# Expert-layer token selection as two 64-row products with four groups each, and a new instruction order on all engines

## The chip, the cores and the metric

One core of one Trainium2 chip runs the whole program in one launch. The metric is device time in microseconds (us), the median of several runs; lower is better.

## The reference, cut to what matters

A Perceiver-like block over 16 sequences of 64 tokens with width 256: differential cross-attention to 256 context rows, two self-attention layers (the second with a 64-token window, which at 64 tokens is the causal mask), and a sparse expert layer. Only the expert layer is changed in what it computes with. Its tokens stand in groups of 16; each of 64 slots (16 experts times 4) picks in each group the token with the largest logit:

```
grouped = x.reshape(x.shape[:-2] + (-1, ne, d))
logits = jnp.einsum('...btd,des->...btes', grouped, controller) + tie
perm = (logits == jnp.max(logits, axis=-3, keepdims=True))
```

The picked token rows go through a small two-layer network of their slot (64 hidden units, ReLU), and the results are added back to the rows that they came from.

## The kernel before, in words

The 1024 token rows are eight tiles of 128 rows (two sequences each). Five stages run as a software pipeline: keys, maxima and queries of the cross-attention (tile t0), its scores and values (t1), its output and the first self-attention layer (t2), the second layer (t3), and the expert layer's choice and selection (t4). `whole_pipeline` calls `first_turns`, then `turn` for n = 2 to 6 with t0 = n, t1 = n-1 and so on, then `last_turns`. The stage t4 takes part in the turns n = 4, 5 and 6 (tiles 0 to 2). Tiles 3 to 7 are selected in `last_turns`, which also holds the rest of the expert layer: `expand` (first layer, part 0 for tiles 0 to 3 and part 1 for tiles 4 to 7), `contract` (second layer), `slots_to_rows` (four DVE transposes a part), `scatter` (back to the rows, one a tile), `combined` (add to x) and the stores.

There is no scheduler on the chip. Each engine has a list of calls written out in order, and semaphores join them; an engine that waits holds everything behind it in its list. Eight PSUM banks are given out by the table `ROOM`; banks are reused by many products, so the order and the table belong together.

The selection of one tile in the kernel before:

- `with_ties`, `best_logit`, `chosen` (DVE, L1246 to L1253) make the 0/1 matrix perm_m of the tile; `turn_choice` (TensorE, L1911) turns it.
- `choice_by_group` (DVE, L1259) spreads it from PSUM into perm_bd: for each of eight groups the 64 slots, zero in the rows of other groups, 128x512.
- `xf_upper` (ACT, L587) and `xf_lower` (POOL, L400) split the normalised rows xf into two fp32r parts.
- `select(c)` (TensorE, L1915), once for each half c of the width: two products, xf_hi and xf_lo, each with all 128 rows against the 512 columns of perm_bd, into one bank (sel0 or sel1).
- `selected(tile, c)` (ACT, L591) copies that bank (128x512) to sel_room.

Other names used below: `max_scores` (L1804) has products of 64 rows by 256 columns, the two row halves into two banks; `largest` (L1137) is the DVE reduction of them; `keys_upper` (L541), `values_out` (L544), `k_turned` (L574), `squared` (L523) and `self_probs` (L577) are ACT copies and functions; `q_masked` (L1200) and `averaged` (L1212) are DVE steps of self-attention; `first_residual` (L1217) and `second_residual` (L1220) close a self-attention layer; `kept_warm` (L1754) is TensorE work whose result nobody reads.

Of the kernel before, what the change touches and what calls it, by code (L numbers as in the profile page):

```python
# [13 lines left out]
P = 128  # L14
B, T, D = 16, 64, 256
SC = 256
DC = D // P
# [40 lines left out]
def constants():  # L58
# [13 lines left out]
    c[:, C_GRP:C_GRP + TG] = (p // GT)[:, None] == np.arange(TG)  # L72
# [21 lines left out]
    "probs3": 2, "scores3": 2, "values_of": 5, "sums": 4, "spread": 0, "cross_out": 1,  # L94
# [3 lines left out]
    "xf_t": 0, "logits": 0, "perm_t": 4, "sel0": 7, "sel1": 1, "xn_t": 6,  # L98
# [10 lines left out]
def perceiver_layer(nc, x, ctx_t, xq, xk, xv, xo, lam, norms, gq, kvd_t, kv_up, go, lqkv, lo_w,  # L109
                    ctrl, f1, f2, fbias, const, const_h, out):  # L110
    with ExitStack() as es:
# [111 lines left out]
        perm_bd = sb("perm_bd", [P, TG, SLOTS], F32R)[:, :, :]  # L223
# [14 lines left out]
        def bc(ap, n):  # L238
# [12 lines left out]
          s_probs0 s_pv_mm0 s_o20 s_o2T_mm0 s_o2T0 s_wo_mm0 h_second s_xh c_st_mm0 c_probs0 c_pv_mm c_sum_mm  # L251
          c_st_mm1 c_probs1 c_st_mm2 c_probs2 c_st_mm3 c_probs3 c_sums c_scaled c_z c_att c_zz c_dev2 c_dz c_var_mm
          c_xrstd c_y c_xo_mm c_x2 c_mv c_rstd h_first k_mv k_rstd k_xn k_xnT_mm k_xnT k_q_mm k_qup k_qrest k_qhi
          k_qlo k_ctx_hi k_ctx_lo k_key_mm k_khi k_klo0 k_klo1 k_val_mm0 k_vx0 k_val_mm1 k_vx1 k_max_mm0 k_nmax0
          k_max_mm1 k_nmax1 k_max_mm2 k_nmax2 k_max_mm3 k_nmax3 k_nmparts k_nmT_mm k_nm e_f1_mm e_bi e_re e_f2_mm
          e_cp_a e_cp_v e_t e_px e_sc_mm e_y""".split()
# [41 lines left out]
        def _(sp):  # L298
# [32 lines left out]
            for done, n in enumerate((1, 0, 3, 2, 5, 4, 6, 7)):  # L331
                sp.wait_ge(S["e_y"], done + 1)
                sp.dma_start(out_d[n], x_all[:, n, :]).then_inc(S["y_stored"], 16)
# [4 lines left out]
        def _(pool):  # L338
# [57 lines left out]
            def x_and_h(tile):  # L396
                g.tensor_tensor(x_all[:, tile, :], x_all[:, tile, :], h[1][:, :], ALU.add).then_inc(S["s_xh"], 1)
# [4 lines left out]
            def first_turns():  # L402
# [3 lines left out]
                ctx_lower()  # L406
                pool.wait_ge(S["k_qrest"], 1)
                queries_lower()
                pool.wait_ge(S["xv_upper"], 1)
                value_weights_lower()  # L410
# [7 lines left out]
            def last_turns():  # L418
                pool.wait_ge(S["k_ctx_hi"], 8)
# [3 lines left out]
                x_and_h(4)  # L423
                sines(1)
                pool.wait_ge(S["c_dev2"], 7)
                spread_and_eps()
                queries_lower()
                pool.wait_ge(S["s_xfhi"], 4)
                xf_lower()
                pool.wait_ge(S["s_raw1"], 6)  # L430
                sines(1)
                pool.wait_ge(S["s_raw0"], 7)
                sines(0)
                pool.wait_ge(S["c_dev2"], 8)
                spread_and_eps()
                xf_lower()
                pool.wait_ge(S["c_y"], 8)
                choice_spread(0)
                x_and_h(5)
                pool.wait_ge(S["h_second"], 7)  # L440
                x_and_h(6)
                pool.wait_ge(S["s_raw1"], 7)
                sines(1)
                pool.wait_ge(S["s_raw0"], 8)
                sines(0)
                pool.wait_ge(S["s_xfhi"], 6)
                xf_lower()
                pool.wait_ge(S["h_second"], 8)
                x_and_h(7)
                choice_spread(1)  # L450
# [3 lines left out]
                xf_lower()  # L454
                pool.wait_ge(S["e_sc_mm"], 2)
                choice_spread(3)
                pool.wait_ge(S["s_xfhi"], 8)
# [8 lines left out]
            def turn(t0, t1, t2, t3, t4):  # L466
                if t0 is not None:
                    pool.wait_ge(S["k_ctx_hi"], t0 + 1)
                    ctx_lower()
# [2020 lines left out]
```

## Time and profile before

| | us |
|---|---|
| median of 3 runs (lowest, highest) | 315.94 (314.82, 316.93) |
| the profiled execution, its own time | 317.37 |
| its span, first to last instruction | 315.5 |
| TensorE busy in the span | 297.1 (94%) |
| VectorE (DVE) busy | 217.9 (69%) |
| ScalarE (ACT) busy | 171.8 (54%) |
| GpSimd (POOL) busy | 90.3 (29%) |

The profiled execution is 1.87 us longer than its span. Matmuls overlap and their ends are modelled, so what one group of matmuls costs TensorE's stream is read from its start to the start of the next group, not from its duration. The turns n = 2 to 6 start at 38.2, 63.3, 92.9, 123.9 and 154.8 us, `last_turns` at 185.8.

### The profile page before, as it was taken

To read this page: it belongs to the slowest core of one execution; us is meant where nothing else is said; L and a number is where in the kernel's file an instruction comes from. 1 tells how busy PE (TensorE), PEld (TensorE's weight loads), DVE (VectorE), ACT (ScalarE), POOL (GpSimd) and SP (SyncE) were. 2 spreads that over 40 slices of the span, in tenths; PEclk is the share of its full clock that TensorE was granted. 3 is DMA by queue.
4 is the path that set the end of the run, shared out by engine and by line. 5 is a ranking of instruction groups with operands and counts; after the bars stand their busy time and mean duration, and the time that the engine had idled before them with its cause. 6 is when DMAs were issued, how large, how long until landed. Compare 5 with 4: busy or idle time off the path is not lost.

```text
span 315.5 us, 10227 instructions
## 1 busy us (share of the span) xinstructions
PE 297.1 (94%) x4494; PEld 239.5 (76%) x4496; DVE 217.9 (69%) x458; ACT 171.8 (54%) x432; POOL 90.3 (29%) x152
## 2 busy tenths in 40 slices
PE   7899999999999999999999999999999999679936
PEld 7688778778777878788878787878797775357826
DVE  1865946956993899389848984986396777972262
ACT  3435476477547665866585569364945748223100
POOL 3724040332061316131612253030213204018100
PEclk9999999999999999999999999999999999969987
DMA  7999420020002000200020000000072000001002
GB/s 231 336 405 383 145 70 3 2 70 2 0 2 69 3 2 2 68 2 2 2 69 2 2 3 0 3 2 2 2 244 92 5 2 2 0 2 50 23 0 69
DMA packets 14331, 18.71 MB, mean 59 GB/s; under 512 B 1104, under 2 KB 13904, under 8 KB 14032
## 3 DMA queue, kind: packets, MB, share of 16 engines
q1 hardware_dynamic: 14288, 18.08, 17.1%
q8 instruction: 35, 0.57, 0.8%
q14 instruction: 8, 0.07, 0.1%
HBM read 17.02 MB, written 1.05 MB: 57 GB/s over the span
## 4 chain that ended last, share of the span: by engine, by line
PE 79%; DVE 16%; issue 2%; ACT 1%; POOL 0%; DVEq 0%; POOLq 0%
PE bank L1765 13%; PE bank L1843 9%; PE bank L1828 8%; PE bank L1773 5%; PE bank L1783 5%; PE bank L1759 5%; DVE sel_room L1238 4%; PE bank L1949 4%; PE bank L1889 4%; PE bank L1927 4%; PE bank L1878 4%; DVE nmax L1137 3%; PE bank L1804 3%; PE bank L1821 3%; PE bank L1915 3%; PE bank L1938 2%
## 5 line engine op out<-in xcount | busy, mean ns | idle before, releaser
L1137 DVE TENSOR_REDUCE nmax<-bank 128x4 f32<-128x1024 f32 x32 | 37.7, 1218 | 3.6 <-PE bank L1804 3.5
L357 POOL TENSOR_TENSOR rot_s<-raw,cst 128x160 f32<-128x160 f32 x32 | 18.9, 616 | 45.1 <-ACT raw L562 45.1
L371 POOL TENSOR_TENSOR ctx_lo<-f_w,ctx_hi 128x256 fp32r<-128x256 f32 x32 | 22.6, 739 | 26.6 <-ACT ctx_hi L538 26.6
L394 POOL TENSOR_TENSOR room<-room 128x256 f32<-128x256 f32 x8 | 5.8, 729 | 76.1 <-ACT room L520 56.5
L514 ACT ACTIVATE probs<-bank 128x1024 f32<-128x1024 f32 x24 | 24.0, 1028 | 1.1 <-PE bank L1843 1.0
L1765 PE MATMUL bank<-qkv_w,hn_t 128*128 128x384 f32 x64 | 23.7, 498 | 0.0
L1828 PE MATMUL bank<-q_hi,k_hi 64*128 64x256 f32 x128 | 20.6, 319 | 0.0
L364 POOL TENSOR_TENSOR q_lo<-room,cst 128x256 fp32r<-128x256 f32 x32 | 18.6, 613 | 4.3 <-DVE room L1122 4.3
L1200 DVE TENSOR_TENSOR q_bd<-bank,cst 128x1024 f32<-128x1024 f32 x16 | 19.2, 1219 | 0.8 <-PE bank L1759 0.6
L1783 PE MATMUL bank<-xv_hi,ctx_hi 128*128 128x256 f32 x64 | 19.3, 302 | 0.0
L1173 DVE TENSOR_TENSOR rot_c<-raw,cst 128x320 f32<-128x320 f32 x16 | 8.3, 531 | 15.8 <-ACT raw L562 15.7
L1183 DVE TENSOR_REDUCE qk_ss<-turn_r 128x20 f32<-128x320 f32 x16 | 7.8, 485 | 15.6 <-ACT turn_r L565 15.6
L1783 PE MATMUL bank<-xv_hi,ctx_lo 128*128 128x256 f32 x64 | 18.1, 282 | 0.0
L1783 PE MATMUL bank<-xv_lo,ctx_hi 128*128 128x256 f32 x64 | 18.1, 282 | 0.0
L1828 PE MATMUL bank<-q_lo,k_hi 64*128 64x256 f32 x128 | 18.0, 278 | 0.0
L1828 PE MATMUL bank<-q_hi,k_lo 64*128 64x256 f32 x128 | 18.0, 277 | 0.0
L1878 PE MATMUL bank<-q_bd,room 64*64 64x256 f32 x256 | 17.5, 380 | 0.0
L1927 PEld LDWEIGHTS bank<-sel_room,f_room 128*64 128x64 f32 x512 | 15.5, 138 | 2.4 <-issue 1.5
L1927 PE MATMUL bank<-sel_room,f_room 128*64 128x32 f32 x512 | 16.3, 223 | 0.0
L1765 PE MATMUL bank<-o_w,hn_t 128*128 128x256 f32 x64 | 15.8, 387 | 0.5 <-ACT hn_t L580 0.5
L1765 PEld LDWEIGHTS bank<-qkv_w,hn_t 128*128 128x128 f32 x64 | 11.0, 190 | 6.3 <-issue 0.8
L400 POOL TENSOR_TENSOR xf_lo<-xf,xf_hi 128x256 fp32r<-128x256 f32 x8 | 5.8, 730 | 34.1 <-ACT xf_hi L587 34.1
(163 smaller groups left out, 838.7 us busy)
## 6 DMA issues: line engine op xcount, KB each, us to landing
f_w<-in_ctx_t SPq DMA_DIRECT2D x16, 256.0 KB, 3.2
f_room<-in_f SPq DMA_DIRECT2D x1, 4096.0 KB, 17.2
f_w<-in_f SPq DMA_DIRECT2D x1, 2560.0 KB, 11.3
f_w<-in_f SPq DMA_DIRECT2D x1, 1536.0 KB, 11.4
out<-x_all SPq DMA_DIRECT2D x8, 128.0 KB, 1.7
x_all<-in_x SPq DMA_DIRECT2D x1, 896.0 KB, 8.4
csth<-in_const_h SPq DMA_DIRECT2D x1, 672.0 KB, 6.3
sel_room<-in_lqkv SPq DMA_DIRECT2D x1, 384.0 KB, 6.8
```

What stands on the lines that cost most here:

```text
L357: last = g.tensor_tensor(rot_s[l][:, :, to], src[:, :, fr], sin, ALU.mult)
L364: last = g.tensor_tensor(q_lo[:, :, :, j, :], q_rest, rows, ALU.mult)
L371: last = g.tensor_tensor(ctx_lo[:, c, s], ctx_s[:, c, s], ctx_hi[:, c, s].bitcast(F32), ALU.subtract)
L514: a.activation(probs[ROOM[f"probs{i}"]][:, :, :], two_banks(f"scores{i}"), ACT.Exp, scale=HD ** -0.5).then_inc(S[f"c_probs{i}"], 1)
L1137: v.tensor_reduce(nmax[:, 4 * i:4 * i + 4], two_banks(f"max{i}").rearrange("p v (a s) -> p (v a) s", a=2), AX, ALU.max, negate=True).then_ ...
L1200: v.tensor_tensor(q_bd[l][:, :, :, :, :].rearrange("p c b j t -> p (c b) j t"), one_bank(f"q_t{l}")[:, 0:D].rearrange("p (u t) -> p u t", ...
L1765: last = mm(dst, lhs_t[:, c, :], w[:, c, :], start=(c == 0), stop=(c == DC - 1))
L1783: last = mm(one_bank(f"values{b}")[:, s * D:s * D + D], x_part[:, c, o:o + P], w[:, c, :], start=(c == 0 and x_part is ctx_hi and w is xv_ ...
L1828: last = mm(dst[:, hv, s * SC:s * SC + SC], kk[rows, c, k0:k0 + P], qq[rows, c, b, :, :].rearrange("p j t -> p (j t)"), start=False, stop= ...
L1843: last = mm(dst[32 * r:32 * r + 32, o:o + P], w, pr[:, r // 2, p0:p0 + P], start=(s == 0), stop=(s == SCC - 1))
L1878: last = mm(dst[b * T:b * T + T, hv, c * D:c * D + D], k_t[l][rows, c, b * T:b * T + T], q_bd[l][rows, c, b, :, :].rearrange("p j t -> p ( ...
L1927: last = mm(dst[a * FF:a * FF + FF, (2 * r + h) * 32:(2 * r + h) * 32 + 32], f1_w[:, c, slot * FF:slot * FF + FF], sel_t[part][:, c, at, : ...
```

## The change

Selection. The group pattern in the constants repeats after four groups, perm_bd holds four groups (128x256), and `select` has no argument: for each half c of the width and each part, one product with rows 0 to 63 (groups 0 to 3) and one with rows 64 to 127 (groups 4 to 7), 256 columns each, the two row halves into two banks ("sel" takes banks 2 and 3, where the second layer's turned q and k and its scores also lie). That is eight products a tile in one call instead of four in two calls. `selected` copies, for each c, half of both banks.

```diff
-    c[:, C_GRP:C_GRP + TG] = (p // GT)[:, None] == np.arange(TG)
+    c[:, C_GRP:C_GRP + TG] = (p // GT % 4)[:, None] == np.arange(TG)
-        perm_bd = sb("perm_bd", [P, TG, SLOTS], F32R)[:, :, :]
+        perm_bd = sb("perm_bd", [P, TG // 2, SLOTS], F32R)[:, :, :]
...
             def selected(tile, c):
                 to = sel_t[tile // 4][:, c, :, tile % 4 * TG:tile % 4 * TG + TG]
-                a.copy(to, one_bank(f"sel{c}").rearrange("p (g s) -> p s g", g=TG)).then_inc(S["s_sel"], 1)
+                a.copy(to.rearrange("p s (v g) -> p s v g", v=2),
+                       two_banks("sel")[:, :, c * 256:c * 256 + 256].rearrange("p v (g s) -> p s v g", g=TG // 2)).then_inc(S["s_sel"], 1)
...
             def choice_by_group():
-                shape = [P, TG, 4, 16]
+                shape = [P, TG // 2, 4, 16]
...
-            def select(c):
-                for part in (xf_hi, xf_lo):
-                    last = mm(one_bank(f"sel{c}"), part[:, c * P:c * P + P], perm_bd.rearrange("p g s -> p (g s)"),
-                              start=(part is xf_hi), stop=(part is xf_lo))
+            def select():
+                for c in range(DC):
+                    for part in (xf_hi, xf_lo):
+                        for v in range(2):
+                            rows = slice(v * HALF, v * HALF + HALF)
+                            last = mm(two_banks("sel")[:, v, c * 256:c * 256 + 256], part[rows, c * P:c * P + P],
+                                      perm_bd[rows, :, :].rearrange("p g s -> p (g s)"),
+                                      start=(part is xf_hi), stop=(part is xf_lo))
                 last.then_inc(S["s_sel_mm"], 1)
```

Order. The lists of all engines and the table `ROOM` are written anew, in `first_turns`, `turn` and `last_turns`; some semaphores are split in two. In a turn TensorE now begins with `turn_h(1)`, `turn_maxima`, `cross_out`, `self_qkv(1)`; the selection stands once, and the second layer's scores wait for both copies of it:

```diff
+                if t4 is not None:
+                    pe.wait_ge(S["s_qkT1"], t4 + 2)
+                    pe.wait_ge(S["s_qbd1"], t4 + 2)
+                    select()
                 if t0 is not None:
                     keys(0)
...
                 if t3 is not None:
                     pe.wait_ge(S["s_qkT1"], t3 + 1)
                     pe.wait_ge(S["s_qbd1"], t3 + 1)
+                    passed(pe, "s_sel", 2 * t3)
                     self_scores(1)
```

On ACT both `selected` calls follow `queries_upper`, ahead of `keys_upper(1)`, `values_out(1)`, `k_turned(0)`, `squared`, `keys_upper(0)` and the two `self_probs`; before, one call stood there and the other after `o_turned(1)`. On DVE `first_residual` now opens a turn, before `keys_lower(1)` and `maxima_turned`.

Near the end, DVE runs `slots_to_rows(0, 2)` after the normalised rows of tile 7 (before: all four transposes ahead of `second_residual(7)`), and TensorE's list becomes:

```diff
                 turn_choice(6)
+                kept_warm("sel", 3)
+                select()
+                turn_xf()
+                logits()
                 pe.wait_ge(S["e_t"], 4)
                 scatter(0)
-                scatter(1)
-                turn_xf()
-                select(0)
-                logits()
-                select(1)
                 turn_choice(7)
-                scatter(3)
-                select(0)
-                select(1)
-                scatter(2)
+                scatter(1)
+                select()
+                scatter(2)
+                scatter(3)
                 expand(1, 0)
```

(waits left out). Two other calls of `kept_warm` go: four matmuls ahead of the first `keys(0)` and two ahead of tile 7's `self_values(1)`. POOL's `choice_spread(2)` and `(3)` wait for `scatter(0)` and `(1)`. The stores go out in the order 3, 2, 1, 0, 4, 5, 6, 7 instead of 1, 0, 3, 2, 5, 4, 6, 7.

## Rows read from the trace of the kernel before

**Rows 1.** Page, parts 1 and 2: busy time; granted TensorE clock in 40 slices.

```profile
PE 297.1 (94%) x4494; PEld 239.5 (76%) x4496; DVE 217.9 (69%) x458; ACT 171.8 (54%) x432; POOL 90.3 (29%) x152
...
PEclk9999999999999999999999999999999999969987
```

**Rows 2.** Windows by stage: length, busy time (instructions) of each engine, clock, DMA, GB/s.

```profile
38.20:62.80 24.60, 23.85 (x344) 19.27 (x344) 16.96 (x32) 14.75 (x35) 7.24 (x11) 1.00 0.08 24
62.80:92.90 30.10, 29.88 (x418) 23.82 (x417) 22.67 (x49) 20.08 (x48) 8.84 (x14) 1.00 0.07 19
...
123.90:154.80 30.90, 30.76 (x425) 25.03 (x424) 23.44 (x53) 20.13 (x52) 9.52 (x15) 1.00 0.06 19
...
185.80:262.00 76.20, 75.34 (x1221) 61.28 (x1220) 55.09 (x130) 46.07 (x129) 18.62 (x30) 1.00 0.12 37
262.00:289.65 27.65, 22.48 (x322) 14.19 (x322) 20.39 (x37) 12.06 (x32) 8.89 (x15) 0.88 0.05 15
289.65:315.50 25.85, 18.29 (x516) 15.67 (x512) 8.38 (x13) 1.67 (x4) 3.00 (x6) 0.86 0.09 28
```

**Rows 3.** Timeline of TensorE, turn n = 5: `select(0)` and what follows (start, us).

```profile
141.42 0.50 PE L1915 MATMUL bank<-perm_bd,xf_hi 128*128 128x512 f32 x1
141.76 0.39 PE L1915 MATMUL bank<-perm_bd,xf_lo 128*128 128x512 f32 x1
142.00 1.03 PE L1759 MATMUL bank<-cst,turn_r 128*128 128x128 f32 x8
```

**Rows 4.** Timeline of TensorE: two calls of `max_scores` in a row, and one alone.

```profile
146.75 0.74 PE L1804 MATMUL bank<-k_hi,q_hi 64*128 64x256 f32 x8
147.42 1.13 PE L1889 MATMUL bank<-v_bd,room 128*64 128x34 f32 x32
...
200.37 0.51 PE L1804 MATMUL bank<-k_hi,q_hi 64*128 64x256 f32 x4
200.81 0.50 PE L1773 MATMUL bank<-ctx_hi,xk_hi 128*128 128x512 f32 x1
```

**Rows 5.** Groups by line: busy us, mean ns; idle before, releaser.

```profile
L591 ACT COPY sel_room<-bank 128x512 f32<-128x512 f32 x16 | 9.3, 588 | 8.2 <-PE bank L1915 8.1
...
L1259 DVE TENSOR_TENSOR perm_bd<-bank,cst 128x512 fp32r<-128x512 f32 x8 | 5.4, 679 | 1.2 <-PE bank L1915 0.8 <-PE bank L1911 0.4
...
L1154 DVE TENSOR_TENSOR room<-bank,room 128x256 f32<-128x256 f32 x8 | 3.4, 420 | 1.3 <-ACT room L517 1.2
```

**Rows 6.** Groups by line: steps of the turn's second half.

```profile
L1137 DVE TENSOR_REDUCE nmax<-bank 128x4 f32<-128x1024 f32 x32 | 37.7, 1218 | 3.6 <-PE bank L1804 3.5
...
L541 ACT CAST k_hi<-bank 128x512 fp32r<-128x512 f32 x16 | 9.5, 591 | 8.9 <-PE bank L1773 8.9
...
L577 ACT ACTIVATE room<-bank 128x1024 f32<-128x1024 f32 x8 | 8.2, 1024 | 6.9 <-PE bank L1878 6.9
```

**Rows 7.** Timeline of DVE: transposes of part 0, tile 7's last residual and rows.

```profile
271.19 1.96 DVE L1238 STREAM_TRANSPOSE sel_room<-sel_room 128x1024 f32<-128x1024 f32 x1
...
275.86 3.73 DVE L1238 STREAM_TRANSPOSE sel_room<-sel_room 128x1024 f32<-128x1024 f32 x2
279.50 0.40 DVE L1220 TENSOR_TENSOR x_all<-bank,x_all 128x256 f32<-128x256 f32 x1
...
281.18 0.41 DVE L1119 TENSOR_SCALAR xf<-x_all,mean_var,rstd 128x256 f32<-128x256 f32 x1
```

**Rows 8.** Timeline of TensorE: scatters of tiles 0 and 1, tile 7's turn, the rest.

```profile
279.65 3.64 PE L1949 MATMUL bank<-sel_room,room 128*32 128x128 f32 x64 [1.13 <-DVE sel_room L1238]
283.23 0.69 PE L1759 MATMUL bank<-cst,xf 128*128 128x128 f32 x2
...
286.42 1.12 PE L1949 MATMUL bank<-sel_room,room 128*32 128x128 f32 x32
...
289.65 3.92 PE L1927 MATMUL bank<-sel_room,f_room 128*64 128x32 f32 x128
...
306.57 6.27 PE L1949 MATMUL bank<-sel_room,q_bd 128*32 128x128 f32 x128 [4.89 <-DVE sel_room L1238]
```

More of the change, by code:

```diff
@@ L1022, in turn @@
                 if t4 is not None:
-                    act.wait_ge(S["s_sel_mm"], 2 * t4 + 1)
+                    act.wait_ge(S["s_sel_mm"], t4 + 1)
                     selected(t4, 0)
+                    selected(t4, 1)
+                if t0 is not None:
+                    act.wait_ge(S["k_key_mm1"], t0 + 1)
+                    keys_upper(1)
+                    values_out(1)
+                if t2 is not None:
+                    k_turned(0)
                 if t1 is not None:
@@ new lines, in first_turns @@
+                pe.wait_ge(S["k_khi0"], 2)
+                pe.wait_ge(S["k_qrest"], 2)
+                max_scores(0)
+                cross_values(2, True)
+                cross_values(1, False)
+                cross_values(3, True)
+                cross_values(2, False)
+                cross_values(3, False)
+                pe.wait_ge(S["k_klo0"], 2)
+                fold()
+                pe.wait_ge(S["k_nmax3"], 2)
+                max_scores(2)
+                pe.wait_ge(S["c_other"], 1)
@@ new lines, in first_turns, with last_turns @@
+                max_scores(1)
+                values(1)
+                pe.wait_ge(S["c_dz"], 1)
+                cross_spread()
+                pe.wait_ge(S["qkv_folded"], 6)
+                values(0)
+            def last_turns():
+                pe.wait_ge(S["h_second"], 5)
+                turn_h(1)
+                turn_maxima()
+                cross_out()
+                pe.wait_ge(S["s_hT1"], 5)
+                self_qkv(1)
+                pe.wait_ge(S["k_nm"], 7)
+                scores(1)
+                scores(2)
+                pe.wait_ge(S["c_x2"], 6)
+                scores(0)
+                pe.wait_ge(S["c_probs1"], 7)
+                scores(3)
+                pe.wait_ge(S["k_xn"], 8)
+                turn_xn()
+                pe.wait_ge(S["h_first"], 6)
+                turn_h(0)
+                pe.wait_ge(S["c_probs0"], 7)
+                cross_values(0, True)
+                cross_values(0, False)
+                pe.wait_ge(S["k_xnT"], 8)
+                queries()
+                self_qkv(0)
+                pe.wait_ge(S["k_ctx_lo"], 8)
+                pe.wait_ge(S["c_probs2"], 7)
+                keys(0)
+                keys(1)
+                pe.wait_ge(S["k_qhi"], 8)
+                pe.wait_ge(S["k_khi0"], 8)
+                max_scores(2)
+                cross_values(1, True)
+                cross_values(1, False)
@@ L2229, in last_turns @@
                 turn_h(1)
-                contract(0, 1)
+                pe.wait_ge(S["s_perm"], 18)
+                turn_choice(5)
                 pe.wait_ge(S["s_hT1"], 8)
                 self_qkv(1)
-                contract(0, 2)
+                pe.wait_ge(S["s_sel"], 10)
+                contract(0, 1)
                 pe.wait_ge(S["s_xf"], 7)
@@ L2249, in last_turns @@
                 self_scores(1)
[L2250 to L2252 removed]
+                logits()
                 pe.wait_ge(S["s_probs1"], 8)
[L2254 removed]
                 self_values(1)
[L2256 removed]
+                select()
                 pe.wait_ge(S["s_o21"], 16)
@@ L2306, in turn @@
             def turn(t0, t1, t2, t3, t4):
+                if t3 is not None:
+                    pe.wait_ge(S["h_second"], t3 + 1)
+                    turn_h(1)
                 if t1 is not None:
@@ L2413, in turn @@
                     cross_spread()
+                if t0 is not None:
+                    pe.wait_ge(S["k_nmax3"], t0 + 1)
+                    max_scores(2)
+                if t2 is not None:
+                    pe.wait_ge(S["s_o20"], 2 * t2 + 2)
+                    turn_o(0)
+                if t0 is not None:
+                    max_scores(1)
                 if t3 is not None:
@@ L2433, in turn @@
                     self_out(0)
+                if t3 is not None:
+                    pe.wait_ge(S["s_o2T1"], t3 + 1)
+                    self_out(1)
+                if t0 is not None:
+                    values(0)
             pe.wait_ge(S["presets"], 8)
```

1192 lines of the change are left out of this document (539 added, 653 removed), and 18 rows, old and new, of the table ROOM.

## The prediction

> **What bounds the kernel now.** I read the page first. TensorE is busy for 94% of the span, DVE for 69%, and the granted clock stands at full speed until the last sixth [rows 1]; the busy share alone doesn't say whether TensorE or a wait bounds a stage, so the windows by stage came next [rows 2]. In a turn with all five stages TensorE is busy 30.76 of 30.90 us while DVE has 23.44 and ACT 20.13: there a product that goes is a gain, as long as no chain over DVE and ACT is nearly as long. The first 76.2 us of the last turns are as dense (75.34 busy). From 262 us that ends: to 289.65 DVE is busy 20.39 of 27.65 us, TensorE 22.48 at a mean clock of 0.88, and a chain through DVE decides; the last 25.85 us are expand, contract, transposes and scatter in a line. So the change has to be priced by stage, not over the span.
>
> **The change part by part.**
>
> *The products.* A call of `select` costs TensorE's stream 142.00 - 141.42 = 0.58 us [rows 3], and a tile has two calls: 1.16 us. The new products have the shape of `max_scores`, 64 rows by 256 columns with the two row halves into two banks. Two calls of it in a row are eight such products, as many as the new `select` has, and cost 147.42 - 146.75 = 0.67 us; a single call costs 200.81 - 200.37 = 0.44 [rows 4]. So a pair of halves adds 0.23 / 2 = 0.12 us, which is one product's 256 columns and not two: the halves run side by side. What is left of 0.67 after four pairs (0.47) is 0.20 for going into this shape and out of it. I take 0.67, the nearest row: 0.49 us less for each of the eight tiles, 3.9 us in all where TensorE decides. The bounds: without the 0.20 it is 0.47 (0.69 less), and with halves one after the other 8 x 0.12 + 0.20 = 1.16 (nothing less).
>
> That the edges cost something agrees with the Trainium skill, page "TensorEngine Tiling (Array Packing)", section "Key Properties": changing the tiling mode, and not just the tile, drains TensorE. By it the new call, alone between whole products, pays a drain on either side; if the rule did not hold here the gain would be the 0.69 and the eight tiles 5.5 us. The rows fit the rule in size but don't show it as the cause.
>
> *The copies.* `choice_by_group` goes from 128x512 at 0.68 us to 128x256; the nearest row of that shape out of PSUM took 0.42 [rows 5], so 0.26 us less of DVE a tile, which counts only where DVE decides. `selected` still moves 128x512 in 0.59 us [rows 5] from two banks in place of one; bounds 0.5 to 0.7, and I take 0.59.
>
> *Turns n = 4 to 6.* Two limits. TensorE's stream: 30.96 us from turn start to turn start, less 0.49, is 30.5. The chain of waits, walked through the new lists: `select` can start some 17.9 us into the turn (`select(0)` now starts 17.5 into it) and its products land 0.8 later. Then ACT has four copies of 128x512 in a row (two `selected`, `keys_upper(1)`, `values_out(1)`; 0.59 each [rows 5, 6], about 0.5 in a row, estimated), `k_turned(0)` and `squared` (some 0.35 each, from 0.42 for 128x256 [rows 5]), and `keys_upper(0)` 0.59: 3.2 us, to 21.9. `max_scores(0)` follows and lands at 22.9. DVE: two `largest` at 1.22 [rows 6], to 25.3; four short steps of self-attention, 1.6, to 26.9; two more `largest`, to 29.2; then `cross_normalised`, `maxima_parts` and both residuals, 1.4 in all, to 30.6, where `turn_h(1)` opens the next turn. The short steps are estimated at 0.35 to 0.42 from the 128x256 row. So this chain and not TensorE sets the turn, by little: 30.6 against 30.96, 0.36 less, three times: **-1.1**. TensorE's fillers (`self_out` twice and `values(0)`) end at 30.4 in the same walk, so moving `turn_h(1)` ahead of `turn_maxima` and `cross_out` costs 0.2, included. Behind the new wait of `self_scores(1)` for both copies stands all of TensorE's list; `keys(0)` before it (1.4 us) hides the copies but for 0.2, and without that cover they would cost 1.2 a turn.
>
> *Turns n = 2 and 3.* No selection, only the order. The turn n = 2 has 0.75 us without TensorE work [rows 2] and more that is hidden in modelled ends; walked the same way the new turn is about 1 us shorter, n = 3 about 0.3. A walk leaves small delays out, so I take a third: **-0.4**, bounds +0.6 and -1.3.
>
> *First turns.* The four `kept_warm` products stood in a wait for ctx_lo, so taking them out gives nothing unless the clock falls; DVE's chain of maxima before the first turn has the same steps. Zero, within 0.5.
>
> *Last turns to 262 us.* Two selections (tiles 3 and 4) at 0.49: **-1.0**. The stage is too long to walk; TensorE idles 0.86 of 76.2 us, so a new order can win little and lose more: bounds -2.0 and +2.0.
>
> *262 to 289.65 us.* Tile 7's last residual waits for all four transposes of part 0: they run from 271.19 to 279.50 with four short steps between, one takes 1.87 to 1.96 [rows 7]. In the new list one transpose stands behind tile 7's normalised rows, so these come some 1.9 us earlier. TensorE now turns them, and makes the logits, before the scatters: before, `turn_xf` of tile 7 waited from 281.6 to 283.23 behind 3.64 us of `scatter(0)` and `(1)` [rows 7, 8]. What is late next: `scatter(0)` waits for the moved transpose, until about 281.6, and the choice of tile 7 follows it. From there `scatter(0)` 1.8 and `scatter(1)` 1.1 to 1.8 (at half and at full clock, [rows 8]), `select`, two scatters at 1.1 bring `expand(1, 0)` to 286.5 to 288.0 instead of 289.65, on the time of the trace before. I take 287.5: **-2.1**. POOL's spreads for `scatter(2)` and `(3)` now start after `scatter(0)` and `(1)`, but need 1.2 us each and have a scatter's length or more. The three `kept_warm` products lie in the wait for perm_bd. Tile 5's shorter `choice_by_group` ahead of this, on DVE's chain: **-0.2**.
>
> *289.65 to the end.* The same expand, contract, transposes and four scatters (6.27 us [rows 8]). The stores' new order moves the first one later, but only the last one, after `combined(7)`, ends the run. Zero. Splitting semaphores costs nothing that any row shows.
>
> Sum: -1.1 - 0.4 - 1.0 - 2.1 - 0.2 = **-4.8 us**, so 317.37 - 4.8 = 312.6 us for the profiled execution (span 310.7 and 1.87 around it). That execution is 1.43 above the median of the runs shown; from 315.94 the forecast is **311.1 us**.
>
> **The rivals.**
>
> 1. *The copies set the turn.* ACT's seven calls between `select` and `max_scores(0)` come out 0.7 us longer, or `q_masked(1)` frees `select` later; every such 0.1 us goes straight into turns 4 to 6. With 3 x 0.7 and 1.5 more in the dense last turns, 3.6 of the 4.8 is gone: 314.7. For it: the walk has no slack there, and the skill's same page, section "PSUM Bottleneck", warns that tiling speeds up products and not the emptying of their banks. Against: ACT has 10 us free in a turn [rows 2].
> 2. *The halves don't run side by side,* since fp32r products with a perm_bd just written differ from `max_scores`: a gain of zero in the products, -2.2 left from the order: 313.7. Against it: 0.67 for eight products [rows 4].
> 3. *The clock, the other side.* TensorE is granted only half its clock (1.2 of 2.4 GHz) for parts of 270 to 290 us [rows 1], and got it back, before `scatter` of tile 3 at 286.42, after working without a break from 279.65; a scatter takes 1.8 us before and 1.1 after [rows 8]. In the new order TensorE's list waits at `scatter(0)`, at `turn_choice(7)` and at `select` in just that stretch. If full speed is not back when `expand(1, 0)` starts, the 12 us of expand and contract take up to 1.7 times as long, 8.8 more: 311.1 + 8.8 = 319.9, slower than before. It decides at `expand(1, 0)`. Against: the three `kept_warm` products and 5 us of scatters stand there.
> 4. *The order takes waits out as well.* A turn's TensorE stream has about 1.8 us of edges and waits by my count of the shortest price of each group; if half of them go, the turns give 2.5 more and the dense stage 2: 306.6. Against: the chain over DVE above, at 30.6.
>
> **How the numbers follow.** A measurement of this kernel can tell about 1% from no change, 3.2 us: 312.8 to 319.1 counts as the same. Forecast: 0.54 (0.46 of it faster, 0.08 the same). Rival 1: 0.25 (0.20 the same, and 0.05 slower where the order loses more than it did in the walk). Rival 2: 0.03, the same, as it lies just inside. Rival 3: 0.08, slower. Rival 4: 0.10, faster. Together 0.56 faster, 0.31 the same, 0.13 slower. The range goes from rival 4's 306.5 to 317.5, the forecast with the losing bounds of turns and last turns (+1.7, +3.0) and a little of the tail's (+1.7).
>
> **What would show it.** Right: 64*128 rows with 128x256 on the line of `select` and 0.65 to 0.70 us of stream; perm_bd at 0.42; turn starts 30.5 to 30.7 apart; `expand(1, 0)` at about 285 us (289.65 - 4.8); clock 1.00 from there to the end of contract. Wrong: turns of 31 us or more with TensorE waiting at `self_scores(1)` or `max_scores(0)` (rival 1); `select` at 1.1 us (rival 2); a `contract` longer than 1.1 us after 287 (rival 3); a stage from the last turn's end to the contracts of part 0 that is longer than now, which would refute the -1.0 there.

## The result and the profile after

The changed kernel takes 315.29 us (median of 22 runs, 314.02 to 319.01), the kernel before, run beside it, 317.12 (22 runs, 314.82 to 319.14): a ratio of 0.9942, 95% interval 0.9923 to 0.9962. That is 0.6% faster, on the same side as the forecast and within its range, but 1.8 us where 4.8 were forecast, and inside the 1% that the prediction counts as the same. (The 311.1 started from 315.94, the median of three runs; from 317.12 the same 4.8 would be 312.3.) The ratios here and below leave out the few executions, two of these 22, that took over 1.5% more than the fastest of their kernel; the medians hold them. The profiled execution took 317.24 us (span 315.4) against 317.37 before, both at a mean granted clock of 0.978.

Executions of one kernel get different mean clocks, and their time goes with it, so from here on kernels are compared at one clock too. Medians in us, with the number of runs, over the runs of this study whose clock is on record:

| mean granted clock | before (95 runs) | changed (34 runs) |
|---|---|---|
| 0.995 | none | 314.08 (10) |
| 0.989 | 315.18 (5) | 315.02 (11) |
| 0.984 | 316.20 (18) | 315.57 (5) |
| 0.978 | 317.47 (71) | 317.24 (3) |
| lower | 318.40 (1) | 318.08 to 319.01 (5) |

At one mean clock the change is worth 0.2 to 0.6 us. The rest of the 1.8 goes with the higher clock that its executions more often get. (A mean clock doesn't say where the clock was low: between 274 and 286 us it was 0.72 in the profile of before and 0.61 in that of the changed kernel, both 0.978 in the mean.)

The page's busy times and clock slices, for [rows 1]:

```profile
PE 295.3 (94%) x4524; PEld 239.1 (76%) x4525; DVE 223.5 (71%) x458; ACT 171.5 (54%) x432; POOL 91.6 (29%) x152
...
PEclk9999999999999999999999999999999999859998
```

Windows by the stages of [rows 2] (length, busy time and instructions of PE, PEld, DVE, ACT, POOL, clock, DMA share, GB/s):

```profile
38.98:64.77 25.79, 24.79 (x349) 19.99 (x348) 18.55 (x36) 14.98 (x35) 7.41 (x11) 1.00 0.07 23
64.77:93.78 29.01, 29.01 (x415) 23.82 (x413) 23.07 (x46) 18.28 (x47) 9.31 (x14) 1.00 0.06 20
124.53:155.28 30.75, 30.70 (x430) 25.24 (x428) 24.65 (x53) 20.13 (x53) 9.69 (x15) 1.00 0.06 19
186.03:262.00 75.97, 74.41 (x1223) 59.41 (x1221) 53.39 (x126) 46.52 (x128) 19.23 (x31) 1.00 0.12 37
262.00:290.48 28.48, 24.20 (x340) 16.29 (x340) 19.85 (x36) 13.06 (x35) 7.56 (x13) 0.82 0.01 2
```

A full turn is 30.75 us, not 30.6, and TensorE is busy for 30.70 of it: its stream sets the turn. The chain through DVE ends at 154.79 with `first_residual` (L1218), 0.28 us before `turn_h(1)` (L1747) reads its result, and TensorE's products run up to that call without a gap:

```profile
154.38 0.41 DVE L1218 TENSOR_TENSOR h<-bank,h 128x256 f32<-128x256 f32 x1
```

```profile
154.94 0.29 PE L1771 MATMUL bank<-xv_hi,ctx_lo 128*128 128x256 f32 x1
155.07 0.38 PE L1747 MATMUL bank<-cst,h 128*128 128x128 f32 x2
```

Between 262 us and `expand(1, 0)` the stage is 28.48 us, longer than the 27.65 of before, at a lower clock (0.82 against 0.88).

TensorE in turn n = 5: the selection, for [rows 3] (start, us):

```profile
142.47 0.38 PE L1906 MATMUL bank<-perm_bd,xf_hi 64*128 64x256 f32 x2
142.69 0.28 PE L1906 MATMUL bank<-perm_bd,xf_lo 64*128 64x256 f32 x2
142.81 0.28 PE L1906 MATMUL bank<-perm_bd,xf_hi 64*128 64x256 f32 x2
142.93 0.28 PE L1906 MATMUL bank<-perm_bd,xf_lo 64*128 64x256 f32 x2
143.13 0.50 PE L1761 MATMUL bank<-ctx_hi,xk_hi 128*128 128x512 f32 x1
```

From 142.47 to 143.13 the stream pays 0.66 us, where 0.67 was forecast and two calls cost 1.15 before. The same turn further on, for [rows 4]: `max_scores` (L1792) now stands once in a pair (0.71) and twice alone (0.43 each, around `turn_o(0)`), and `cross_spread` (L1836) ahead of it costs 0.63.

```profile
147.06 0.78 PE L1792 MATMUL bank<-k_hi,q_hi 64*128 64x256 f32 x8
147.77 1.13 PE L1877 MATMUL bank<-v_bd,probs 128*64 128x34 f32 x32
...
149.76 0.70 PE L1836 MATMUL bank<-room,cst 128*128 128x256 f32 x2
150.39 0.50 PE L1792 MATMUL bank<-k_hi,q_hi 64*128 64x256 f32 x4
150.82 0.44 PE L1884 MATMUL bank<-cst,q_t 128*128 128x128 f32 x2
151.19 0.50 PE L1792 MATMUL bank<-k_hi,q_hi 64*128 64x256 f32 x4
151.62 0.44 PE L1884 MATMUL bank<-cst,q_t 128*128 128x128 f32 x2
```

What each kind of work costs the stream in turn n = 5, summed from start to next start over the timelines of both kernels, in us:

```
                    before   after   difference
select                1.15    0.66    -0.49
keys                  3.36    3.07    -0.29   (select(0) waited for perm_bd)
projections           5.36    5.26    -0.10
transposes of rows    1.99    1.91    -0.08
max_scores            1.35    1.57    +0.22
cross_spread          0.43    0.63    +0.20
turn_o                0.50    0.65    +0.15
values                3.00    3.14    +0.14
turn_choice           0.02    0.11    +0.09
all else                              -0.04
turn                 30.96   30.76    -0.20
```

The lists by line, for [rows 5]:

```profile
L594 ACT COPY sel_room<-bank 128x512 f32<-128x512 f32 x16 | 9.0, 589 | 10.5 <-PE bank L1906 10.5
...
L1260 DVE TENSOR_TENSOR perm_bd<-bank,cst 128x256 fp32r<-128x256 f32 x8 | 3.3, 416 | 0.9 <-PE bank L1899 0.9
```

DVE in the tail, for [rows 7]: tile 6's last residual, then the steps of tile 7's second layer, the transposes, tile 7's last residual and rows:

```profile
263.40 0.42 DVE L1221 TENSOR_TENSOR x_all<-bank,x_all 128x256 f32<-128x256 f32 x1 [0.26 <-PE bank L1753]
...
266.23 1.10 DVE L1179 TENSOR_SCALAR v_bd<-raw,hrs 64x64 f32<-64x64 f32 x2
...
269.17 0.68 DVE L1229 COPY sel_room<-bank 128x512 f32<-128x512 f32 x1
269.77 0.41 DVE L1194 TENSOR_TENSOR turn_r<-rot_c,qk_rn 128x256 f32<-128x256 f32 x1
270.10 0.42 DVE L1190 TENSOR_TENSOR turn_r<-rot_c,qk_rn 128x256 f32<-128x256 f32 x1
270.44 0.68 DVE L1229 COPY sel_room<-bank 128x512 f32<-128x512 f32 x1
271.05 1.22 DVE L1201 TENSOR_TENSOR q_bd<-bank,cst 128x1024 f32<-128x1024 f32 x1
272.19 3.75 DVE L1239 STREAM_TRANSPOSE sel_room<-sel_room 128x1024 f32<-128x1024 f32 x2
...
281.42 0.42 DVE L1221 TENSOR_TENSOR x_all<-bank,x_all 128x256 f32<-128x256 f32 x1 [1.55 <-PE bank L1753]
```

TensorE over the same time, for [rows 8]: `turn_q` and `self_scores` of tile 7, `scatter(0)`:

```profile
270.57 0.66 PE L1747 MATMUL bank<-cst,turn_r 128*128 128x128 f32 x4 [1.43 <-DVE turn_r L1190]
272.33 0.41 PE L1860 MATMUL bank<-csth 64*64 64x512 bf16 x4 [1.10 <-DVE q_bd L1201]
...
285.46 1.12 PE L1941 MATMUL bank<-sel_room,room 128*32 128x128 f32 x32
```

DVE spreads the values (1.10) and copies slots (three of 0.68) around the scaling of tile 7's keys and queries; TensorE waits 1.43 and 1.10 us for it, and `self_scores` starts at 272.33 where it stood at 269.99. After the move the last residual waits for TensorE (1.55 us, at half clock) and not for the transposes. `scatter(0)` runs in 1.12 us, at full clock.

### The profile page after: what moved, and what is told of

Its sections match the earlier page's. It is cut to its first block, busy times and chain, and to the rows that moved or that the text cites. A ratio compares the mean times of both kernels' runs of the same rounds, so it can differ in the third digit from the quotient of the medians.

```text
span 315.4 us, 10274 instructions
## 1 busy us (share of the span) xinstructions
PE 295.3 (94%) x4524; PEld 239.1 (76%) x4525; DVE 223.5 (71%) x458; ACT 171.5 (54%) x432; POOL 91.6 (29%) x152
## 4 chain that ended last, share of the span: by engine, by line
PE 76%; DVE 16%; ACT 4%; DMA 2%; issue 1%; SPq 1%; DVEq 0%
PE bank L1753 13%; PE bank L1816 8%; PE bank L1831 7%; PE bank L1771 6%; PE bank L1761 5%; PE bank L1877 5%; PE bank L1747 4%; PE bank L1919 4%; PE bank L1866 3%; PE bank L1941 3%; PE bank L1792 3%; PE bank L1809 3%; DVE nmax L1138 3%; PE bank L1781 2%; DVE q_bd L1201 2%; DVE sel_room L1239 2%
## 5 line engine op out<-in xcount | busy, mean ns | idle before, releaser
L364 POOL TENSOR_TENSOR q_lo<-room,cst 128x256 fp32r<-128x256 f32 x32 | 19.5, 640 | 42.5 <-DVE room L1123 42.5
L1174 DVE TENSOR_TENSOR rot_c<-raw,cst 128x320 f32<-128x320 f32 x16 | 9.0, 560 | 25.4 <-ACT raw L565 25.4
L1753 PE MATMUL bank<-o_w,hn_t 128*128 128x256 f32 x64 | 16.7, 403 | 0.5 <-ACT hn_t L583 0.5
L1792 PE MATMUL bank<-k_hi,q_hi 64*128 64x256 f32 x128 | 14.3, 318 | 1.5 <-DVE nmax L1138 1.2
L1792 PEld LDWEIGHTS bank<-k_hi,q_hi 64*128 64x128 f32 x128 | 9.4, 185 | 8.1 <-issue 5.2
```

The costliest lines, as they stand in the source:

```text
L364: last = g.tensor_tensor(q_lo[:, :, :, j, :], q_rest, rows, ALU.mult)
L1753: last = mm(dst, lhs_t[:, c, :], w[:, c, :], start=(c == 0), stop=(c == DC - 1))
L1792: last = mm(two_banks(f"max{i}")[:, hv, a * SC:a * SC + SC], q_hi[rows, c, b, 2 * a:2 * a + 2, :].rearrange("p j t -> p (j t)"), k_hi[rows ...
```

## The experiments

No part of the computation is left out in any of them; e4, e8, e9 and e11 add products that nobody reads. Ratios are to the kernel before, run beside each. In the diffs waits are left out.

| run | median us (runs) | ratio, 95% interval | at one clock |
|---|---|---|---|
| e1_whole_products | 318.50 (12) | 1.0046 (1.0019 to 1.0072) | 0.995: 317.44; 0.989: 318.64 |
| e2_maxima_paired | 318.52 (12) | 1.0041 (1.0008 to 1.0074) | 0.995: 316.70; 0.989: 317.95 |
| e3_tail_dve_order | 319.91 (7) | 1.0088 (1.0053 to 1.0124) | 0.978: 319.63 |
| e4_kept_warm | 315.75 (12) | 0.9961 (0.9932 to 0.9990) | 0.995: 314.07; 0.989: 315.40; 0.984: 316.62 |
| e5_halves_old_order | 320.11 (6) | 1.0095 (1.0063 to 1.0127) | 0.989: 319.22 |
| e6_transpose_back | 318.34 (12) | 1.0017 (0.9993 to 1.0041) | 0.984: 317.33 |
| e7_choice_ahead | 321.55 (5) | 1.0144 (1.0117 to 1.0172) | 0.968: 321.94 |
| e8_choice_ahead_warm | 317.15 (12) | 1.0001 (0.9981 to 1.0021) | 0.995: 316.68 |
| e9_before_warm | 315.74 (12) | 0.9946 (0.9925 to 0.9966) | 0.995: 314.81; 0.989: 315.78 |
| e10_halves_other_banks | 316.70 (12) | 0.9978 (0.9953 to 1.0003) | 0.978: 316.63 |
| e11_halves_other_banks_warm | 315.13 (8) | 0.9947 (0.9921 to 0.9972) | 0.995: 314.56 |
| e12_changed_again | 314.92 (12) | 0.9940 (0.9909 to 0.9971) | (in the first table) |

**e1: the halves alone undone, in the new order.**

```diff
-    two_banks("sel")[:, v, c * 256:c * 256 + 256], part[rows, c * P:c * P + P], perm_bd[rows]
+    two_banks("sel")[:, c, :], part[:, c * P:c * P + P], perm_bd        # 128 rows, 512 columns
```

> The changed kernel with the selection alone taken back to whole products (128 rows, eight groups, 512 columns, one bank for each half of the width, the choice spread 128x512); the new order stays. Theory 1 (TensorE's stream sets the dense stages): select goes from 0.66 to about 1.15 us a tile, the turns n = 4 to 6 grow from 30.75 to about 31.24 us, tiles 3 and 4 cost the same 0.49 each, so +2.4 us by 262 us and 0 to 1 us in the tail: 317.7 to 318.7 us against 315.3 of the changed kernel, level with the kernel before. Theory 2 (the chain through ACT and DVE sets the turn, as forecast): the later and longer choice on DVE counts as well, 0.75 us a turn, turns of 31.5 us, 319 us and more. Rival (the saving lies beside other work): turns stay within 0.15 us of 30.75 and the time within 0.7 us of 315.3.

The stream of TensorE in turn n = 5:

```profile
142.19 0.47 PE L1903 MATMUL bank<-perm_bd,xf_hi 128*128 128x512 f32 x1
...
142.96 0.39 PE L1903 MATMUL bank<-perm_bd,xf_lo 128*128 128x512 f32 x1
143.18 0.39 PE L1760 MATMUL bank<-ctx_hi,xk_hi 128*128 128x512 f32 x1
```

3.2 us slower than the changed kernel, and 3.4 (at 0.995) to 3.6 (at 0.989) at one clock. Turns of 31.36 us: 0.61 more, of which 0.39 is in the stream up to `self_scores(1)` and 0.22 in waits behind it (0.04 at `self_scores`, 0.17 at the first pair of `max_scores`, for ACT's `self_probs`, which stands behind the copies). So the halves are worth nearly the 3.9 us that the forecast saw in eight tiles; its sum had counted on 2.3 (-1.1 in the turns, -1.0 and -0.2 behind them), and the tail adds 1.0 (6.83 + 9.81 against 6.58 + 9.04 in the table of stages below). The new order with whole products is slower than the kernel before: 318.64 against 315.18 at a clock of 0.989. The order loses nearly what the halves win.

**e2: the last two `max_scores` of a turn in a row again.**

```diff
+                ROOM["self_of0"] = 1        # in the turns, was 4
                     max_scores(2)
-                    turn_o(0)
                     max_scores(1)
+                    turn_o(0)
```

> The changed kernel with one pair of 64-row groups put side by side again in the turns: the first layer's self_values go to bank 1, so that the last two max_scores stand in a row as in the kernel before, ahead of turn_o(0), instead of one on each side of it. Theory 1 (the turn is TensorE's stream, and each change between 64-row and 128-row products costs about 0.2 us, which the new order pays more often): two such changes fewer, each of the five turns shorter by 0.2 to 0.35 us, 30.75 to about 30.45 in n = 4 and 5; 1.0 to 1.6 us in all, 313.7 to 314.3 us. Theory 2 (the chain through DVE sets the turn): the products end at the same time or later for DVE, turns within 0.1 us of 30.75, 315.3 us.

```profile
152.12 0.74 PE L1794 MATMUL bank<-k_hi,q_hi 64*128 64x256 f32 x8
152.79 0.66 PE L1886 MATMUL bank<-cst,q_t 128*128 128x128 f32 x4
153.69 0.48 PE L1755 MATMUL bank<-o_w,hn_t 128*128 128x256 f32 x1 [0.24 <-ACT hn_t L585]
```

The pair costs 0.67 (152.12 to 152.79) where the two alone cost 0.43 each: 0.19 for one group that stands apart. That agrees with the rule on drains that the forecast weighed (the Trainium skill, "TensorEngine Tiling (Array Packing)", "Key Properties"): the same products, another neighbour, another price. But bank 1 comes free only after `largest(0)`: `self_values`, whose second call now waits for that bank, took 0.27 more, `turn_o` 0.25 more for the average that came later, and turns grew to 31.19. The expectation of 314 us missed: it priced the edges and not the bank.

**e3: DVE's list for tile 7's second layer anew** (the old places of the moved calls are left out; on ACT `xf_turned` moves behind the roots).

```diff
                 cosines(1)
                 qk_sums(1)
                 slots_out_v(1)
                 rotated(1)
+                q_scaled(1)
+                k_scaled(1)
+                q_masked(1)
+                values_spread(1)
                 slots_out_v(2)
...
+                slots_to_rows(0, 0)
                 second_residual(7)
                 normalised(xf[:, :], 2, 7, "s_xf")
+                slots_to_rows(0, 1)
+                slots_to_rows(0, 3)
                 slots_to_rows(0, 2)
                 with_ties()
```

> The changed kernel with DVE's list for tile 7's second layer written anew: cosines, sums, rotation, scaling and q_masked ahead of values_spread and of two of the slots_out copies, and one transpose instead of three between them and tile 7's last residual; ACT's logs and roots ahead of xf_turned. If tile 7's chain through DVE (270.57 us start of turn_q, 1.43 us of waiting) is what the new order lost in the tail: turn_q starts at about 269, second_residual(7) 2 to 4 us earlier than 281.42, expand(1, 0) at about 288.5 instead of 290.48, 313 to 314 us. If the granted clock sets the tail instead (half from about 272.5 to 283), the products of that stretch keep their half-clock lengths and the gain is under 0.7 us.

DVE, and TensorE's wait:

```profile
279.84 5.49 DVE L1239 STREAM_TRANSPOSE sel_room<-sel_room 128x1024 f32<-128x1024 f32 x3
```

```profile
285.39 1.94 PE L1941 MATMUL bank<-sel_room,room 128*32 128x128 f32 x32 [3.80 <-DVE sel_room L1239]
```

The chain did come forward: `self_scores` at 270.84 (was 272.33), selection of tile 6 at 279.27 (was 282.89). Then three transposes stood where one had, TensorE waited 3.80 us for them and came out at half clock (a scatter of 1.94), and `expand(1, 0)` came 2.0 us later than in the changed kernel, at 292.51. In the changed kernel the transposes lie in waits of that chain.

**e4: unread products in two waits of TensorE (1.43 and 1.10 us).**

```diff
+                kept_warm("k_t0", 5)
                 turn_q(1)
                 turn_k(1)
+                kept_warm("k_t0", 4)
                 self_scores(1)
```

> The changed kernel with nothing moved, but products that nobody reads in two of TensorE's waits: five (some 1.1 us) ahead of turn_q and four (some 0.9 us) ahead of self_scores of tile 7's second layer. If the granted clock sets the tail: no fall of the clock between 272 and 283 us, self_scores 1.1 instead of 1.46 us, logits 0.7 instead of 1.2, self_values 1.1 instead of 1.9, self_out 1.4 instead of 2.07, so second_residual(7) about 2 us earlier and 313.3 to 314 us in most executions. If DVE's chain sets it: the same time within 0.7 us, 314.6 to 316. If the waits do not matter to the clock, the same falls as before and the same time.

In the profiled execution the clock stays at 1.00 from 262 to 302 us and tile 7's last residual comes at 279.02, 2.4 us earlier:

```profile
279.02 0.42 DVE L1221 TENSOR_TENSOR x_all<-bank,x_all 128x256 f32<-128x256 f32 x1
```

None of the 12 runs got less than 0.984, where 8 of 34 did without; but at 0.989 a run takes 315.40 against 315.02 and at 0.984 316.62 against 315.57, so the products cost about what they hold. The median does not gain.

**e5, e10: the halves without the new order.** The Trainium skill says that row tiles write to different PSUM banks and can't have one bank at a time ("TensorEngine Tiling (Array Packing)", "Gotcha 1: PSUM Pressure"), so the old places need two free banks at once. No run here puts both halves into one bank, so that is cited and not shown. e5 takes the new kernel's banks, e10 those that `select(0)` and `select(1)` had:

```diff
# e5, in a turn
-                keys(0); select(0); turn_k(0); turn_q(1); turn_k(1); turn_q(0); keys(1)
+                keys(0); turn_k(0); turn_q(1); turn_k(1); turn_q(0); select(t4); keys(1)    # banks 2, 3
-                self_values(0); select(1); cross_spread()
+                self_values(0); cross_spread()
# e10, in a turn
-                keys(0); select(0); turn_k(0)
+                keys(0); select(t4); turn_k(0)                                              # banks 7, 1
-                self_values(0); select(1); cross_spread()
+                self_values(0); cross_spread()
```

> The kernel before, in its own order and bank table, with the selection alone changed to halves: in the turns one call of eight products into banks 2 and 3, ahead of keys(1), with both copies after keys_upper(0) and self_scores(1) behind them; for tiles 3 to 7 one call at the place of the old second call, into banks 1 and 7, copied in four pieces. Theory (halves worth 3.2 to 3.6 us, the new order's other moves cost them again): turns n = 4 to 6 shrink from 30.96 to 30.3 to 30.5 us, 3.0 us less in all with the tail's copies paid: 313.5 to 315 us against 317.3 of the kernel before, and not above the changed kernel's 315.3. Rival (the gain needs the new order, as the copies stand in front of self_scores(1) and the turn's chain then sets it): turns at 30.9 us or more, 316.5 to 318 us.

TensorE at the selection:

```profile
145.32 0.39 PE L1928 MATMUL bank<-perm_bd,xf_hi 64*128 64x256 f32 x2 [1.44 <-DVE q_bd L1210]
```

Banks 2 and 3 hold the turned q and k until `q_masked(1)` has read them, and that step is late in the old order: turns of 32.42 us, and 320.11 in all, above both expected ranges.

> The kernel before, in its own order, with the selection in halves whose two banks are those that it had for select(0) and select(1) (7 and 1): one call of eight products at the old place of select(0), each copy takes one bank (four groups, both halves of the width) and both stand at the old place of the first. In e5_halves_old_order the wait for q_masked(1), which banks 2 and 3 bring, cost 1.65 us a turn. If the halves are worth 0.5 to 0.6 us a tile without any new order: turns n = 4 to 6 of 30.3 to 30.5 instead of 30.96, 2.5 to 3.5 us less in all, 314 to 315 us, and faster than the changed kernel at one clock. Rival (the copies or the chain through DVE set the turn in the old order): turns at 30.9 or more, 317 us.

TensorE (`turn_o(1)`) and DVE (the maxima, then the average that it waits for):

```profile
150.38 0.44 PE L1897 MATMUL bank<-cst,q_t 128*128 128x128 f32 x2 [0.22 <-DVE q_t L1213]
```

```profile
147.35 2.36 DVE L1138 TENSOR_REDUCE nmax<-bank 128x4 f32<-128x1024 f32 x2 [0.23 <-PE bank L1805]
149.62 0.25 DVE L1210 RECIPROCAL rec<-bank 128x16 f32<-128x16 f32 x1
149.91 0.42 DVE L1213 TENSOR_TENSOR q_t<-bank,rec 128x256 f32<-128x256 f32 x1
```

The selection costs 0.66 in place of 1.15 here too, but the turn goes from 30.96 to 30.87 only: `turn_o(1)` waits for an average behind two `largest`, and `cross_spread` with the wait costs 0.92 in place of 0.43. The second `select` had stood in that wait. So in the old order what the halves free is spent again: 0.20 of the 0.49 at `cross_spread` is its price right behind `self_values` (0.63 in the changed kernel too), the rest the wait for DVE. At a clock of 0.978 e10 takes 316.63 against 317.47 before, so 0.8 us arrives; the halves need another order to pay in full.

**e6: one transpose back.**

```diff
                 slots_to_rows(0, 3)
+                slots_to_rows(0, 2)
                 second_residual(7)
...
-                slots_to_rows(0, 2)
                 with_ties()
```

> The changed kernel with one move undone: slots_to_rows(0, 2) stands again ahead of tile 7's last residual, as in the kernel before. If the move is worth the forecast 1.9 us: the residual at about 281.9 instead of 281.42 on DVE's side only when TensorE's self_out is not later, xf of tile 7 about 0.5 to 1.9 us later, expand(1, 0) the same amount later, 316 to 317 us. If the residual waits for self_out (the wait of 1.55 us on TensorE before it in the profile) and not for the transposes, the transpose lies in that wait and only the 0.4 us that sticks out is lost: 315.3 to 315.8 us.

```profile
276.64 3.72 DVE L1239 STREAM_TRANSPOSE sel_room<-sel_room 128x1024 f32<-128x1024 f32 x2
280.27 0.39 DVE L1221 TENSOR_TENSOR x_all<-bank,x_all 128x256 f32<-128x256 f32 x1
```

The residual follows the transposes without a wait. From tile 7's `self_scores` to `expand(1, 0)` the traced run of e6 takes 16.97 us. The changed kernel traced at the same mean clock of 0.984 (e12) takes 16.60, and e4, at full clock, 15.62. So undoing the move costs 0.4 us in the like pair and 1.4 at most, not 1.9. The runs at 0.984 differ by 1.8 (317.33 against 315.57), and that is not the move alone: of the 1.5 between the two traced ones (316.93 and 315.46) 0.8 lies behind the first transpose of part 1, where the lists are the same. The median loses 3.0 and is above both expected ranges, as the mean clock of the runs also falls, from 0.986 to 0.978; why is open.

**e7, e8: the choice ahead of the transposes, `expand` ahead of the scatters; then with unread products in the waits.**

```diff
+                turn_choice(7); select(); expand(1, 0); expand(1, 1)
                 scatter(0); scatter(1); scatter(2); scatter(3)
-                select(); expand(1, 0)
# e8: 27 kept_warm products in six waits, 269 to 286 us
```

> The changed kernel with the tail written anew: tile 7's chain through DVE as in e3_tail_dve_order, but its choice and selection ahead of the last two transposes of part 0, expand(1, 0) and (1, 1) ahead of the four scatters of part 0 (in other banks), stores in the order 0 to 7. Theory (e3 won 3.6 us at select of tile 6 and lost it because three transposes then stood ahead of tile 7's choice): select of tile 7 at 283 to 284 instead of 287.8, expand(1, 0) at 285 to 286, the last contract 1.5 to 2.5 us earlier, 312.8 to 314 us. Rival (the granted clock falls in the waits of TensorE and eats it): expand, scatter and contract run at half clock for 3 us or more, 315 to 317 us.

> e7_choice_ahead with products that nobody reads in its six waits of TensorE from 269 to 286 us (27 of them, some 5.7 us, all in waits), and nothing else changed. In e7 the two expand calls after 285.9 ran at half clock for 7.0 us and three scatters for 4.6. If the granted clock is what undid e7: clock 1.00 from 262 us to the last contract, expand(1, 0) still at about 286, the two expand calls 3.9 us, the scatters 1.1 each, the last contract some 5 us earlier, 316 to 317 us. If TensorE's work in that stage is what undid it: the same 321 us.

TensorE in e7 (two `expand`, three scatters), then in e8 (two `expand`, two scatters):

```profile
285.87 7.04 PE L1922 MATMUL bank<-sel_room,f_room 128*64 128x32 f32 x128 [1.17 <-ACT sel_room L594]
292.84 4.58 PE L1944 MATMUL bank<-sel_room,room 128*32 128x128 f32 x96
```

```profile
286.63 3.92 PE L1922 MATMUL bank<-sel_room,f_room 128*64 128x32 f32 x128
290.48 2.04 PE L1944 MATMUL bank<-sel_room,room 128*32 128x128 f32 x64
```

`expand(1, 0)` came 4.6 us earlier and ran at half clock. The unread products give the clock back and 4.4 us; what is left is work: the scatters now stand behind `expand`, where before they lay in the waits of tile 7's chain. Neither of e7's expected ranges reached its 321.55.

**e9, e11: unread products in the tail of the kernel before, and of e10.**

```diff
+                kept_warm("k_t0", 8)
                 turn_o(1)
+                kept_warm("k_t0", 2)
                 self_out(1)
                 turn_choice(6)
+                kept_warm("k_t0", 5)
                 scatter(0)
```

> The kernel before with products that nobody reads in three of its waits of TensorE (eight ahead of turn_o of tile 7's second layer, two ahead of self_out, five ahead of scatter(0)), nothing moved. Theory (at one granted clock the two kernels take the same time; the 0.6% between their medians is the clock that the tail gets): mean clock 0.984 to 0.995 instead of 0.978 in most executions, and 315 to 316 us, level with the changed kernel. Rival (the 0.6% is the change's own, in work and waits): 317 us or more whatever the clock.

The window from 274 to 286 us in e9; in the kernel before its clock is 0.72:

```profile
274.00:286.00 12.00, 10.90 (x132) 6.62 (x131) 10.04 (x18) 3.51 (x9) 3.57 (x6) 1.00 0.07 23
```

Fifteen products that nobody reads give the kernel before as much as the whole change does: 0.9946 against 0.9942. All 12 runs have a clock of 0.988 or more, where 5 of 95 had.

> e10_halves_other_banks (old order, halves in banks 7 and 1) with the fifteen unread products of e9_before_warm in the same three waits. If the two effects add (halves in the tail and 0.1 us a turn: 0.9 us less at one clock; the clock held in the tail: 1.7 us less in the median): mean clock 0.984 to 0.995, 314.3 to 315.2 us, a little below the changed kernel, without a new order. Rival (the clock's effect is not there in this order, as with e4_kept_warm, where the unread products cost as much as they held): 315.8 to 316.7 us.

> The changed kernel itself, run beside e11 on one chip: 315.0 to 315.6 us, mean clocks from 0.968 to 0.995 as in its first runs.

315.13 and 314.92 us on one chip: the old order with halves and fifteen products is level with the changed kernel, not below it. No version here beats it by more than can be measured.

## Why the prediction was wrong

The tail, cut at five events that both kernels have, in us from event to event: the start of `last_turns` (186.03), tile 6's last residual (263.40), tile 7's `self_scores` (272.33), its last residual (281.42), `expand(1, 0)` (290.48), the first transpose of part 1. In e9, e4 and e1 the clock is 1.00 up to `expand`.

| stage, to | before | e9 | changed | e4 | e1 |
|---|---|---|---|---|---|
| tile 6's residual | 76.71 | 76.71 | 77.37 | 77.38 | 77.79 |
| tile 7's `self_scores` | 7.49 | 7.49 | 8.93 | 8.92 | 8.94 |
| tile 7's residual | 9.51 | 9.59 | 9.09 | 6.58 | 6.83 |
| `expand(1, 0)` | 10.15 | 8.26 | 9.06 | 9.04 | 9.81 |
| transposes of part 1 | 12.13 | 12.13 | 12.13 | 12.13 | 12.13 |

- **The products: right.** 0.66 for 0.67, `choice_by_group` 0.42, `selected` 0.59. Rival 2 (halves not side by side) falls. e1 gives 3.4 to 3.6 us for the eight tiles at one clock, of 3.9 at most by the forecast's price.
- **Turns n = 4 to 6: -1.1 forecast, -0.6 measured.** The step that failed is the limit. The walk made the chain through ACT and DVE end at 30.6 and TensorE at 30.4 to 30.5; TensorE's stream sets 30.75. It took TensorE's as 30.96 less 0.49, with the other groups at their old prices. DVE's chain ended 30.3 us into the turn, 0.28 before its result was read. The new order takes out 0.47 more, in waits and edges as rival 4 had it, and puts 0.80 in, where groups of another shape now stand apart or next to others (the table of the turn; e2 shows one such place, at 0.19, the cause of the others is argued). Rival 1 (the copies) did not happen, but e1 shows it close: with whole products 0.22 of the turn are waits behind the copies.
- **Turns 2 and 3: -0.4 forecast, +0.1 measured** (25.08 + 29.59 before, 25.79 + 29.01 after). **First turns: 0 forecast, +0.76**, of which 0.2 (18.10 to 18.32 from the first `turn_maxima` to the next) is the order; the rest came with the context rows, whose first cast waits for their DMA and started at 7.94 us instead of 7.18. That is chance: it started at 7.38 in e12, the same kernel, and at 6.84 in e1, which has the new order too.
- **Last turns to 262 us: -1.0 forecast, +0.7 measured.** The bounds allowed it; the term was the two selections alone, and e1 finds 0.4 for these two. Up to the end of the contracts of part 0 the stage grew from 81.9 to 83.1 us, the sign by which the prediction called its -1.0 refuted. What the order loses there, 1.1, was not taken apart by a run.
- **262 us to `expand(1, 0)`: -2.3 forecast, -0.8 measured at full clock.** From tile 7's `self_scores` on, e9 takes 9.59 + 8.26 = 17.85 and e4 6.58 + 9.04 = 15.62, so 2.2 less. That this is the forecast's -2.1 is in part luck: with whole products in the new order (e1) it is 16.64, so the order gives 1.2 of it and the halves 1.0, where the forecast had 2.1 from the order and 0.2 from the shorter choice. The step that failed is the stretch before, from tile 6's last residual to `self_scores`, which the forecast left at its old times and never walked: the new DVE list makes it 1.4 us longer (8.92 against 7.49), and in e3, which takes the values and two of the three copies out of that chain, it is back at 7.51. `expand(1, 0)`, forecast at about 285 us, came at 290.48, and at 288.06 in e4.
- **Rival 3 (the clock).** (Its 8.8 us is 8.4 by its own 12 us and 1.7.) It named `expand(1, 0)` as the place, and there the clock was full. It fell earlier: mostly at half speed, tile 7's last stage costs 9.09 in place of 6.58. e7 shows the rival as it was written, `expand` at 7.04 in place of 3.92, in another order.

At a held clock the terms add to -0.6 + 0.1 + 0.2 + 0.7 + 1.4 - 2.2 = -0.4 us, where e4 and e9 differ by 0.74 at 0.995. The cause is settled in kind: the halves are worth 3.4 us, and the new order, from which the forecast had 2.5 more, costs 2.6 (e1 against e9 at 0.995: 317.44 and 314.81). That the clock alone can be worth the median's 1.8 us is shown by e9; why the changed kernel's runs get the higher one more often is not.

## What to carry to other kernels

Price a new order by its neighbours: walk TensorE's list once more with each group's price beside what now stands ahead of and behind it, since here a saving of 0.49 us met five prices that rose. Walk the stretch that a moved step makes critical as well as the step itself, on every engine. Before crediting a reordering with half a per cent, give the old kernel the same clock, here with fifteen unread products in its waits.

## What the hardware showed unexpectedly

- Runs of one and the same kernel get mean clocks from 0.968 to 0.995 and times that go with them: the changed kernel 314.08 us at 0.995 and 317.24 at 0.978. In the profiles the loss lies in the tail, where TensorE had waited (0.61 in the window from 274 to 286 us).
- Unread products in waits gave 1.7 us in the kernel before (e9, beside 317.47) and 4.4 in e7, and nothing in the changed kernel (e4): e4 took the same as the changed kernel at a clock of 0.995, and 0.4 and 1.0 us more at 0.989 and 0.984.
- Eight 64-row products in a row cost the stream 0.67 us, two groups of four apart 0.86.
